# Attention with a row maximum ahead of each exponential: in each step TensorE makes the product for the maximum first, and three score buffers are counted through

## The chip, the cores and the metric

The kernel runs on one core of one Trainium2 chip. The number that counts is the device time of one launch, in microseconds (us). One more launch was recorded by the hardware profiler; durations and waits are read from that record. The engines are named as the profile names them: PE (TensorE; PEld is its weight load), DVE (VectorE), ACT (ScalarE), POOL (GpSimd) and SP (SyncE, which issues DMAs).

## The reference, cut to what matters

The input is 16 batches of 512 tokens with 128 features. A layer of attention with 16 heads is followed by a layer norm, a mixture of 8 experts (the best 2 of each token) and another layer norm. The change touches only the attention's scores:

```python
x = L0_attn_x                                   # (16, 512, 128)
zq, zk, zv = q @ V, k @ V, v @ V                # per head, rank 8
att = einsum('bhqr,bhkr->bhqk', zq, zk) / sqrt(rank)
att = softmax(att, axis=-1)                     # needs the maximum over the 512 keys of each query
y = einsum('bhqk,bhkr->bhqr', att, zv) @ U.T
x = layernorm(x + y @ Wo.T + bo)
x = layernorm(x + moe(x))                       # 8 experts, top 2, hidden 512
```

## The kernel before, in words

The program has three parts that follow each other: the attention with the routing of the tokens (some 880 us), the experts, the last layer norm. The change lies in the first.

**Bodies and steps.** The attention is a software pipeline written out by hand. One body per batch b does, on every engine, a row of 32 steps (`STEPS`). In one body the exponentials belong to batch b (`cur`), the maxima to the batch after it (`nxt`), the projections to the one after that (`proj`), the output projection, layer norm and choice of experts to the batch before (`prev`), and the token ranks to the one before that (`prev2`). Bodies 0 to 14 have both maxima and exponentials; bodies 2 to 14 have all of these jobs. Body -1 has maxima alone, body 15 exponentials alone.

**One step s**, with the names used below:

- S(s), `scores(s)`, L577: two matmuls side by side in the array that make the transposed scores of two heads (128 keys by 2x512 queries) of batch b. The row maxima are already in the stacked queries, so the result can go into the exponential at once.
- M(s), `maxima(s)`, L593: two matmuls of the same shape, scores of the next batch with the queries in the partitions, from which only the row maximum is taken.
- On ACT the exponential E(s), L677, reads S(s) out of PSUM and writes `probs`. On DVE the reduction R(s), L844, reads M(s) out of PSUM and writes `row_max`.
- After these two products PE has a third job: in an even step `av`, L555 (the products of `probs` of the two steps before with the values: four matmuls in fp32, which the profile counts as eight), in an odd step one of the small jobs in `misc`: transposes, projections, the ranks of tokens. The long ones are the projections of q (step 9, L456), of k (step 15, L474), the output projection (step 11, L462) and that of the values (step 19, L500), and the router's logits (step 27, L529). A reader of the code finds them by `s ==`.
- DVE has small jobs of its own ahead of R(s) in many steps (the choice of experts in steps 0 to 8, the layer norm in 12, routing and scaling in 18 to 22, and some more). It has none in steps 9 to 11, 15 to 17, 25 to 27 and 29.

**What sets the order.** Every engine runs its instructions in the order in which they are written; semaphores count finished instructions, and a wait holds back all that stands behind it on its engine. PE's order in a step is S(s), M(s), then `av` or `misc`.

**The ring.** `score_ps` has three buffers of two PSUM banks. The products of a body use them in turn, S(s) buffer 2s mod 3 and M(s) buffer (2s+1) mod 3. A product waits until the reader of the third product before it is done: S(s) for R(s-2) (L568), M(s) for E(s-1) (L590). The count starts again in each body, so at step 0 these rules don't hold: S(0) takes buffer 0, which M(31) of the body before had, and waits for all of its reductions (L564); M(0) waits for R(30) (L588).

**Other waits.** M(s) also waits, every eight steps, for a part of the stacks of queries and keys that SP loads from DRAM (`stack_loaded`, L584); S(0) and S(16) wait for the row maxima, which go through POOL and a DMA into the stacked queries (L574). SP loads the stacks into a buffer whose last readers are products of the batch two before (L954, L976).

Of the kernel before, what the change touches and what calls it, by code (L numbers as in the profile page):

```python
# [5 lines left out]
B, T, D = 16, 512, 128  # L6
H, R = 16, 8
E, HID = 8, 512
P = 128
# [62 lines left out]
def build_layer(nc, x, wq, bq, wk, bk, wv, bv, wo, bo, u, v, gate_w, w1, b1, w2, b2, out):  # L72
# [20 lines left out]
    with top:  # L93
# [29 lines left out]
        with att:  # L123
# [282 lines left out]
            def schedule(engine, body):  # L406
# [3 lines left out]
                for n in range(-2, B + 2):  # L410
                    body(Batch(0, n), *flags(n))

            with nc.Block() as block:  # L413
                @block.tensor
                def _(pe):
                    def body(b, cur, nxt, proj, prev, prev2):
# [143 lines left out]
                        def scores(s):  # L560
                            c = 2 * (s // GROUP) + s % 2
                            kb = s % GROUP // 2
                            if s == 0:
                                wait(pe, S["red_done"], b.count(STEPS, STEPS))  # L564
                            elif s == 1:
                                wait(pe, S["exp_done"], b.count(STEPS, 0))
                            elif nxt:
                                wait(pe, S["red_done"], n1.count(STEPS, s - 1))  # L568
                            elif s == 2:
                                wait(pe, S["red_done"], b.count(STEPS, STEPS - 1))  # L570
                            else:
                                wait(pe, S["exp_done"], b.count(STEPS, s - 2))
                            if s % (STEPS // 2) == 0:
                                pe.wait_ge(maxrow_loaded[s // (STEPS // 2)], b.count(MAX_LOADS, MAX_LOADS))  # L574
                            for a in range(2):
                                at = slice(a * ROWS, (a + 1) * ROWS)
                                last = nc.tensor.matmul(score_ps[2 * s % 3][:, a, :], k_stack[b.parity][at, c, kb * P:(kb + 1) * P],  # L577
                                                        q_stack[b.parity][at, c, :], start=True, stop=True, tile_position=(a * ROWS, 0))
                            last.then_inc(S["st_done"], 1)

                        def maxima(s):
                            c, g = divmod(s, QT)
                            if s % GROUP == 0:
                                pe.wait_ge(stack_loaded[s // GROUP], n1.count(LOADS, LOADS))  # L584
                            if not cur:
                                wait(pe, S["red_done"], n1.count(STEPS, s - 1))
                            elif s == 0:
                                wait(pe, S["red_done"], b.count(STEPS, STEPS if not prev else STEPS - 1))  # L588
                            else:
                                wait(pe, S["exp_done"], b.count(STEPS, s))  # L590
                            for a in range(2):
                                at = slice(a * ROWS, (a + 1) * ROWS)
                                last = nc.tensor.matmul(score_ps[(2 * s + 1) % 3 if cur else s % 2][:, a, :], q_stack[n1.parity][at, c, g * P:(g + 1) * P],  # L593
                                                        k_stack[n1.parity][at, c, :], start=True, stop=True, tile_position=(a * ROWS, 0))
                            last.then_inc(S["sm_done"], 1)

# [11 lines left out]
                            last.then_inc(experts_ps, 1)  # L608

                        for s in range(STEPS):  # L610
                            if cur:
                                scores(s)
                            if nxt:
                                maxima(s)
                            if idle_scores and s in EXPERT_AT:
                                transpose_expert(EXPERT_AT.index(s))
                            if s == 0 and prev:
                                av(p1, STEPS // 2 - 1)
                            elif s and s % 2 == 0 and cur:
                                av(b, s // 2 - 1)  # L620
                            misc(s)
# [4 lines left out]
                def _(act):  # L626
                    def body(b, cur, nxt, proj, prev, prev2):
# [12 lines left out]
                        for s in range(STEPS):  # L640
                            if nxt and not cur and s in EXPERT_AT:
                                copy_expert(EXPERT_AT.index(s))
                            if s == 1 and prev:
                                y_out(p1, 3)
                            if s == 6 and proj:
                                act.wait_ge(S["xt_done"], n2.count(1, 1))
                                wait(act, S["v_done"], b.count(1, 1))
                                nc.scalar.activation(x_t[n2.parity][:, :], misc_ps[:, :], ACT.Copy).then_inc(S["xt_sb"], 1)
                            if s == 8 and prev:
                                act.wait_ge(S["ynt_done"], p1.count(1, 1))  # L650
                                wait(act, S["wo_done"], p1.count(1, 0))
                                nc.scalar.activation(y_t[:, :], misc_ps[:, :], ACT.Copy).then_inc(S["ynt_sb"], 1)
                            if s == 10 and proj:
                                act.wait_ge(S["q_done"], n2.count(1, 1))
                                wait(act, S["split_done"], n1.count(2, 1))
                                nc.scalar.activation(q_f[:, :], misc_ps[:, :], ACT.Identity, bias=bq_c[:, :], scale=SCALE).then_inc(S["q_sb"], 1)  # L656
                            if s == 16 and proj:
                                act.wait_ge(S["k_done"], n2.count(1, 1))
                                wait(act, S["split_done"], n1.count(2, 2))
                                nc.scalar.activation(k_f[:, :], misc_ps[:, :], ACT.Identity, bias=bk_c[:, :]).then_inc(S["k_sb"], 1)  # L660
                            if s == 26 and prev:
                                act.wait_ge(S["x1t_done"], p1.count(1, 1))
                                wait(act, S["logits_done"], p1.count(1, 0))
                                nc.scalar.activation(x1_t[:, :], misc_ps[:, :], ACT.Copy).then_inc(S["x1t_sb"], 1)
                            if s == 30 and prev:
                                act.wait_ge(S["logits_sb"], p1.count(1, 1))
                                nc.scalar.activation(exps[:, :, :], logits[:, :, :], ACT.Exp).then_inc(S["exps_sb"], 1)
                            if s == 31 and prev:
                                act.wait_ge(S["x1_ready"], p1.count(QT, QT))
                                nc.scalar.activation(rows[p1.parity][1][:, :, 0:D], rows[p1.parity][0][:, :, 0:D], ACT.Copy).then_inc(S["copied"], 1)  # L670
                            if s > GROUP and s % GROUP == 1 and cur:
                                y_out(b, s // GROUP - 1)
                            if cur:
                                act.wait_ge(S["st_done"], b.count(STEPS, s + 1))
                                if s % 2 == 0:
                                    wait(act, S["av_done"], b.count(STEPS // 2, s // 2 - P_RING // 2 + 1))
                                nc.scalar.activation(probs[:, s % P_RING, :, :], score_ps[2 * s % 3][:, :, :], ACT.Exp).then_inc(S["exp_done"], 1)  # L677

                    schedule(act, body)

# [1 line left out]
                def _(dve):  # L682
                    def body(b, cur, nxt, proj, prev, prev2):
# [116 lines left out]
                        for s in range(STEPS):  # L800
# [39 lines left out]
                            if nxt:  # L840
                                dve.wait_ge(S["sm_done"], n1.count(STEPS, s + 1))
                                if s % (STEPS // 2) == 0:
                                    wait(dve, S["maxt_done"], b.count(2, s // (STEPS // 2) + 1))
                                nc.vector.tensor_reduce(row_max[:, s // (STEPS // 2), :, s % (STEPS // 2)],  # L844
                                                        score_ps[(2 * s + 1) % 3 if cur else s % 2][:, :, :], AX.X, ALU.max).then_inc(S["red_done"], 1)
                            if s == 13 and prev:
                                moments(p1)

# [72 lines left out]
                def _(sp):  # L921
                    def body(b, cur, nxt, proj, prev, prev2):
# [28 lines left out]
                            wait(sp, S["xt_done"], b.count(1, 1))  # L951
                            sp.dma_start(x_in[n2.parity][:, :, :], tokens(x_rows, n2)).then_inc(x_loaded[n2.parity], 16)
                        if nxt:
                            wait(sp, S["sm_done"], b.count(STEPS, STEPS))  # L954
                            stacks(n1, HG - 1)
                        if cur:
                            wait(sp, S["xbo_ready"], p1.count(1, 0))
# [360 lines left out]
```

## Time and profile before

| what | us |
|---|---|
| median of three runs (lowest, highest) | 1251.64 (1250.6, 1253.32) |
| the profiled execution | 1255.41 |
| its span, first to last instruction | 1253.7 |
| DVE busy in the span | 1008.4 (80%) |
| PE busy, by modelled ends | 1012.7 (81%) |
| ACT busy | 871.3 (69%) |

Maxima and exponentials run together from about 86 us to about 840 us of the span. Start times below are counted from the start of the span. A row of a time-ordered view is: start, duration, engine, line, operation, output and inputs, shapes, count (xN where N like ones were joined), and in square brackets the idle time ahead of it and what ended that. An engine name in a waits row is followed by what it waited for, the sum, the count and the longest.

### The profile page before, as it was taken

How to read it: one execution, taken by the hardware profiler on the slowest of the kernel's cores; microseconds unless marked ns; L12 is line 12 of the kernel's file. 1: busy time of each engine (PE TensorE's matmuls, PEld its weight loads, DVE VectorE, ACT ScalarE, POOL GpSimd, SP SyncE). 2: the span in 40 equal slices, each digit the busy share in tenths (PEclk: the TensorE clock that was granted, in tenths of full speed). 3: DMA queues.
4: the chain of work that ended last, by engine and by line, in shares of the span. 5: the costliest groups of instructions: out<-in, count | busy, mean ns of one | idle time of the engine just before them, and what ended most of it. 6: DMA issues, size and time to landing. Idle time of an engine off the chain costs nothing. (4 is left out here: it accounts for less than half of the span.)

```text
span 1253.7 us, 24536 instructions
## 1 busy us (share of the span) xinstructions
PE 1012.7 (81%) x7645; PEld 494.9 (39%) x7645; DVE 1008.4 (80%) x2267; ACT 871.3 (69%) x1049; POOL 607.5 (48%) x795
## 2 busy tenths in 40 slices
PE   3478989989899898998988989887359999999700
PEld 1132222222222222322222222222159999999700
DVE  2688899999999999998999989992546666676576
ACT  1047777777777777776777767678259999998535
POOL 1123233554344444554355434343347777777677
PEclk9989999999999999999999999999679999999955
DMA  2841342333423423334233242310122222224385
GB/s 68 264 136 52 99 131 61 103 107 85 132 62 112 142 66 106 73 115 137 60 104 113 85 127 62 92 36 27 33 71 74 67 71 69 70 68 120 112 240 162
DMA packets 146422, 122.70 MB, mean 98 GB/s; under 512 B 20584, under 2 KB 123794, under 8 KB 146336
## 3 DMA queue, kind: packets, MB, share of 16 engines
q1 hardware_dynamic: 129440, 100.49, 28.5%
q0 software_dynamic: 8448, 16.93, 3.9%
q10 hardware_dynamic: 8448, 4.20, 1.2%
q8 instruction: 46, 0.75, 0.2%
q14 instruction: 40, 0.33, 0.1%
HBM read 68.65 MB, written 52.63 MB: 97 GB/s over the span
## 5 line engine op out<-in xcount | busy, mean ns | idle before, releaser
L844 DVE TENSOR_REDUCE row_max<-score_ps 128x2 f32<-128x1024 f32 x512 | 614.1, 1217 | 56.4 <-PE score_ps L593 51.0
L677 ACT ACTIVATE probs<-score_ps 128x1024 f32<-128x1024 f32 x512 | 519.7, 1024 | 183.2 <-PE score_ps L577 176.7
L555 PE MATMUL av_ps<-probs,v_one 128*9 128x512 f32 x2048 | 271.2, 602 | 9.1 <-ACT probs L677 9.1
L577 PE MATMUL score_ps<-q_stack,k_stack 64*128 64x512 bf16 x1024 | 200.5, 390 | 58.2 <-DVE row_max L844 53.4
L593 PE MATMUL score_ps<-k_stack,q_stack 64*128 64x512 bf16 x1024 | 201.2, 390 | 47.6 <-DMA q_stack<-q_stack_d 20.0
L1107 ACT ACTIVATE w_cur<-experts 128x1156 f32 x136 | 158.2, 1165 | 42.2 <-PEq L413 21.0
L577 PEld LDWEIGHTS score_ps<-q_stack,k_stack 64*128 64x128 bf16 x1024 | 48.8, 93 | 345.0 <-DVE row_max L844 201.4
L1168 POOL DMA_INDIRECT y_d<-y_out,place x136 | 136.8, 1006 | 43.5 <-POOL y_out L1163 35.3
L914 POOL DMA_INDIRECT routed_d<-rows,slot_i x128 | 124.4, 972 | 47.9 <-issue 38.6
L1072 PE MATMUL up_ps<-xt_sb,w_cur 128*128 128x128 f32 x1088 | 145.9, 278 | 0.0
L1080 PE MATMUL down_ps<-w_cur,hidden_r 128*128 128x128 f32 x1088 | 143.4, 275 | 0.0
L1072 PEld LDWEIGHTS up_ps<-xt_sb,w_cur 128*128 128x128 f32 x1088 | 134.2, 194 | 0.4 <-DVE xt_sb L1129 0.4
L1080 PEld LDWEIGHTS down_ps<-w_cur,hidden_r 128*128 128x128 f32 x1088 | 132.3, 192 | 0.0
L1146 DVE TENSOR_TENSOR hidden<-up_ps,w_cur 128x512 f32<-128x512 f32 x136 | 94.0, 691 | 42.3 <-PE up_ps L1072 42.0
L387 POOL TENSOR_TENSOR max_parts<-neg_max,zeros 32x128 bf16<-32x128 f32 x32 | 14.3, 446 | 218.7 <-DVE neg_max L690 218.7
L387 POOL TENSOR_TENSOR q_parts<-q_f,zeros 128x512 bf16<-128x512 f32 x15 | 19.1, 1275 | 174.3 <-ACT q_f L656 174.3
L1115 ACT ACTIVATE hidden_r<-hidden 128x512 f32<-128x512 f32 x136 | 85.2, 626 | 6.9 <-DVE hidden L1146 6.1
L593 PEld LDWEIGHTS score_ps<-k_stack,q_stack 64*128 64x128 bf16 x1024 | 51.0, 95 | 95.9 <-ACT probs L677 45.5
L1163 POOL TENSOR_TENSOR y_out<-y_bias,weight 128x128 f32<-128x128 f32 x136 | 53.5, 393 | 37.7 <-DVE y_bias L1134 36.9
L555 PEld LDWEIGHTS av_ps<-probs,v_one 128*9 128x9 f32 x2048 | 30.5, 88 | 91.6 <-issue 81.2
L1134 DVE TENSOR_TENSOR y_bias<-down_ps,w_cur 128x128 f32<-128x128 f32 x136 | 39.7, 292 | 31.8 <-PE down_ps L1080 31.8
L1289 ACT ACTIVATE f_out<-f_res,f_shift,f_rstd 128x128 f32<-128x128 f32 x64 | 26.3, 482 | 42.6 <-DVE f_shift L1254 42.6
(188 smaller groups left out, 1136.4 us busy)
## 6 DMA issues: line engine op xcount, KB each, us to landing
k_stack<-k_stack_d SPq DMA_DIRECT2D x64, 256.0 KB, 5.0
q_stack<-q_stack_d SPq DMA_DIRECT2D x64, 256.0 KB, 5.9
x_rows_sb<-routed_d SPq DMA_DIRECT2D x136, 65.0 KB, 1.8
y_in<-y_d SPq DMA_DIRECT2D x32, 256.0 KB, 4.0
q_stack_d<-q_parts SPq DMA_DIRECT2D x32, 192.0 KB, 2.9
k_stack_d<-k_parts SPq DMA_DIRECT2D x32, 192.0 KB, 2.8
x_in<-L_attn_x SPq DMA_DIRECT2D x16, 256.0 KB, 6.4
q_stack_d<-q_parts SPq DMA_DIRECT2D x32, 128.0 KB, 2.5
```

What stands on the lines that cost most here:

```text
L555: last = nc.tensor.matmul(av_ps[32 * g:32 * g + V_COLS, :], v_one[n.parity][:, kb, HG * hg + g, :], probs[:, (2 * j + g // 2) % P_RING, g ...
L577: last = nc.tensor.matmul(score_ps[2 * s % 3][:, a, :], k_stack[b.parity][at, c, kb * P:(kb + 1) * P], q_stack[b.parity][at, c, :], start= ...
L593: last = nc.tensor.matmul(score_ps[(2 * s + 1) % 3 if cur else s % 2][:, a, :], q_stack[n1.parity][at, c, g * P:(g + 1) * P], k_stack[n1.p ...
L677: nc.scalar.activation(probs[:, s % P_RING, :, :], score_ps[2 * s % 3][:, :, :], ACT.Exp).then_inc(S["exp_done"], 1)
L844: nc.vector.tensor_reduce(row_max[:, s // (STEPS // 2), :, s % (STEPS // 2)], score_ps[(2 * s + 1) % 3 if cur else s % 2][:, :, :], AX.X, ...
L914: nc.gpsimd.indirect_dma_start(routed_d, bass.IndirectOffsetOnAxis(ap=slot_i[p2.parity][:, w, t:t + 1], axis=0), rows[p2.parity][w][:, t, ...
L1072: last = nc.tensor.matmul(up_ps[u % 4][:, h * P:(h + 1) * P], w_cur[u][:, h * P:(h + 1) * P], xt_sb[u % 2][:, :], start=True, stop=True)
L1080: last = nc.tensor.matmul(down_ps[u % 2][:, :], hidden_r[u % 4][:, h, :], w_cur[u][:, HID + h * D:HID + (h + 1) * D], start=(h == 0), stop ...
L1107: nc.scalar.activation(w_cur[u][:, :], experts[:, bass.ds(e, 1), :].rearrange("p a h -> p (a h)"), ACT.Copy).then_inc(M["w_copied"], 1)
L1115: nc.scalar.activation(hidden_r[u % 4][:, :, :], hidden[u % 4][:, :, :], ACT.Relu).then_inc(M["relu_out"], 1)
L1146: nc.vector.tensor_tensor(hidden[u % 4][:, :, :], up_ps[u % 4][:, :].rearrange("p (h t) -> p h t", t=P), w_cur[u][:, B1].unsqueeze(2).to_b ...
L1168: nc.gpsimd.indirect_dma_start(y_d, bass.IndirectOffsetOnAxis(ap=place[u][:, :], axis=0), y_out[u][:, :], None, bounds_check=2 * B * T - 1 ...
```

## The change

In each step PE issues M(s) first, then S(s), then `av` or `misc`. The buffers are counted over all bodies: with n = 32b + s, M has buffer 2n mod 3 and S has (2n+1) mod 3. The waits follow from that: S(s) now waits for R(s-1) instead of R(s-2), M(s) for E(s-2) instead of E(s-1), and step 0 follows the same rule as any other. DVE and ACT keep their orders and only read other buffers. Two waits of SP ahead of loads of the stacks count finished S products in place of finished M products.

```diff
+            def max_bank(b, s):
+                return score_ps[s % 2] if b.c < 0 else score_ps[2 * (b.c * STEPS + s) % 3]
+
+            def exp_bank(b, s):
+                return score_ps[(2 * (b.c * STEPS + s) + 1) % 3]
...
                         def scores(s):
-                            if s == 0:
-                                wait(pe, S["red_done"], b.count(STEPS, STEPS))
-                            elif s == 1:
-                                wait(pe, S["exp_done"], b.count(STEPS, 0))
-                            elif nxt:
-                                wait(pe, S["red_done"], n1.count(STEPS, s - 1))
-                            elif s == 2:
-                                wait(pe, S["red_done"], b.count(STEPS, STEPS - 1))
+                            at_step = b.c * STEPS + s
+                            if at_step + STEPS - 1 < B * STEPS:
+                                pe.wait_ge(S["red_done"], at_step + STEPS)
                             else:
-                                wait(pe, S["exp_done"], b.count(STEPS, s - 2))
+                                pe.wait_ge(S["exp_done"], at_step - 2)
...
                         def maxima(s):
-                            if not cur:
-                                wait(pe, S["red_done"], n1.count(STEPS, s - 1))
-                            elif s == 0:
-                                wait(pe, S["red_done"], b.count(STEPS, STEPS if not prev else STEPS - 1))
+                            at_step = b.c * STEPS + s
+                            if at_step < 2:
+                                wait(pe, S["red_done"], min(at_step + STEPS - 1, STEPS))
                             else:
-                                wait(pe, S["exp_done"], b.count(STEPS, s))
+                                pe.wait_ge(S["exp_done"], at_step - 1)
...
                         for s in range(STEPS):
+                            if nxt:
+                                maxima(s)
                             if cur:
                                 scores(s)
-                            if nxt:
-                                maxima(s)
...
                         if nxt:
-                            wait(sp, S["sm_done"], b.count(STEPS, STEPS))
+                            wait(sp, S["st_done"], b.count(STEPS, 0))
                             stacks(n1, HG - 1)
...
-                            wait(sp, S["sm_done"], n1.count(STEPS, 3 * GROUP))
+                            wait(sp, S["st_done"], b.count(STEPS, 3 * GROUP) if cur else 0)
                             stacks(n2, 2)
```

The count of R runs one batch ahead of that of S, so `at_step + STEPS` finished reductions mean R(s-1) of the same body.

The order on PE in steps 8 to 10 of a body, before. L577 is S, L593 is M, L555 is `av`, L456 the projection of q; the digits behind `score_ps` are the buffers:

```order
L577 MATMUL score_ps1<-q_stack1,k_stack1 128x512 x2
L593 MATMUL score_ps2<-k_stack0,q_stack0 128x512 x2
L555 MATMUL av_ps<-probs,v_one1 9x512 x4
L577 MATMUL score_ps0<-q_stack1,k_stack1 128x512 x2
L593 MATMUL score_ps1<-k_stack0,q_stack0 128x512 x2
L456 MATMUL misc_ps<-x_t1,wq_t 128x512
L577 MATMUL score_ps2<-q_stack1,k_stack1 128x512 x2
L593 MATMUL score_ps0<-k_stack0,q_stack0 128x512 x2
L555 MATMUL av_ps<-probs,v_one1 9x512 x4
```

The same place now; with the new lines S is L578, `av` is L561 and the projection of q is L462:

```order
L593 MATMUL score_ps1<-k_stack0,q_stack0 128x512 x2
L578 MATMUL score_ps2<-q_stack1,k_stack1 128x512 x2
L561 MATMUL av_ps<-probs,v_one1 9x512 x4
L593 MATMUL score_ps0<-k_stack0,q_stack0 128x512 x2
L578 MATMUL score_ps1<-q_stack1,k_stack1 128x512 x2
L462 MATMUL misc_ps<-x_t1,wq_t 128x512
L593 MATMUL score_ps2<-k_stack0,q_stack0 128x512 x2
L578 MATMUL score_ps0<-q_stack1,k_stack1 128x512 x2
L561 MATMUL av_ps<-probs,v_one1 9x512 x4
```

Before, S(s+1) and M(s+1) both stand behind the long job of step s; now only M(s+1) stands directly behind it, and S(s) directly ahead of it.

The order on PE from step 31 of one body over step 0 to step 1 of the next, before:

```order
L577 MATMUL score_ps2<-q_stack1,k_stack1 128x512 x2
L593 MATMUL score_ps0<-k_stack0,q_stack0 128x512 x2
L577 MATMUL score_ps0<-q_stack0,k_stack0 128x512 x2
L593 MATMUL score_ps1<-k_stack1,q_stack1 128x512 x2
L555 MATMUL av_ps<-probs,v_one1 9x512 x4
L577 MATMUL score_ps2<-q_stack0,k_stack0 128x512 x2
L593 MATMUL score_ps0<-k_stack1,q_stack1 128x512 x2
```

The same place now:

```order
L593 MATMUL score_ps2<-k_stack0,q_stack0 128x512 x2
L578 MATMUL score_ps0<-q_stack1,k_stack1 128x512 x2
L593 MATMUL score_ps1<-k_stack1,q_stack1 128x512 x2
L578 MATMUL score_ps2<-q_stack0,k_stack0 128x512 x2
L561 MATMUL av_ps<-probs,v_one1 9x512 x4
L593 MATMUL score_ps0<-k_stack1,q_stack1 128x512 x2
L578 MATMUL score_ps1<-q_stack0,k_stack0 128x512 x2
```

Before, M(31) and the next body's S(0) follow each other into the same buffer 0; now no two neighbours share one.

## Rows read from the trace of the kernel before

**Rows 1.** The page: busy time and instructions of each engine; PE and DVE.
```profile
PE 1012.7 (81%) x7645; PEld 494.9 (39%) x7645; DVE 1008.4 (80%) x2267; ACT 871.3 (69%) x1049; POOL 607.5 (48%) x795
```

**Rows 2.** Stretches of body 1, 8, 10: us; PE, PEld, DVE, ACT, POOL busy; clock, DMA, GB/s.
```profile
132.90:181.10 48.20, 44.54 (x314) 13.47 (x314) 43.97 (x61) 37.32 (x43) 15.85 (x19) 1.00 0.33 95
...
485.20:535.20 50.00, 44.68 (x332) 13.60 (x328) 47.79 (x87) 36.81 (x44) 23.00 (x27) 1.00 0.36 103
...
586.70:638.70 52.00, 46.15 (x332) 13.64 (x328) 47.84 (x88) 37.56 (x43) 23.45 (x27) 0.98 0.32 95
```

**Rows 3.** The page's costliest groups: the reductions and the exponentials.
```profile
L844 DVE TENSOR_REDUCE row_max<-score_ps 128x2 f32<-128x1024 f32 x512 | 614.1, 1217 | 56.4 <-PE score_ps L593 51.0
L677 ACT ACTIVATE probs<-score_ps 128x1024 f32<-128x1024 f32 x512 | 519.7, 1024 | 183.2 <-PE score_ps L577 176.7
```

**Rows 4.** Waits from 120 to 840 us: DVE for M, PE for the reductions.
```profile
DVE row_max L844 <- PE score_ps L593: 29.9, 68, 1.9
...
PE score_ps L577 <- DVE row_max L844: 51.1, 80, 1.6
```

**Rows 5.** PE in order of time, steps 9 to 11 and 27, 28 of body 8.
```profile
498.36 1.12 PE L456 MATMUL misc_ps<-x_t,wq_t 128*128 128x512 f32 x2
499.41 0.39 PE L577 MATMUL score_ps<-q_stack,k_stack 64*128 64x512 bf16 x2
499.64 0.38 PE L593 MATMUL score_ps<-k_stack,q_stack 64*128 64x512 bf16 x2
499.95 1.05 PE L555 MATMUL av_ps<-probs,v_one 128*9 128x512 f32 x8
500.93 0.39 PE L577 MATMUL score_ps<-q_stack,k_stack 64*128 64x512 bf16 x2
...
527.12 1.06 PE L529 MATMUL misc_ps<-gate_t,x_t 128*128 128x8 f32 x8
528.11 0.39 PE L577 MATMUL score_ps<-q_stack,k_stack 64*128 64x512 bf16 x2
```

**Rows 6.** DVE in order of time, reductions of body 8, from step 5 on.
```profile
493.58 1.22 DVE L844 TENSOR_REDUCE row_max<-score_ps 128x2 f32<-128x1024 f32 x1
...
497.61 3.68 DVE L844 TENSOR_REDUCE row_max<-score_ps 128x2 f32<-128x1024 f32 x3
501.61 1.23 DVE L844 TENSOR_REDUCE row_max<-score_ps 128x2 f32<-128x1024 f32 x1 [0.32 <-PE score_ps L593]
...
507.26 4.79 DVE L844 TENSOR_REDUCE row_max<-score_ps 128x2 f32<-128x1024 f32 x4
...
519.11 1.22 DVE L844 TENSOR_REDUCE row_max<-score_ps 128x2 f32<-128x1024 f32 x1
...
530.27 1.23 DVE L844 TENSOR_REDUCE row_max<-score_ps 128x2 f32<-128x1024 f32 x1 [0.29 <-PE score_ps L593]
```

**Rows 7.** DVE at three starts of a body: step 31, step 0, and the longest waits.
```profile
482.65 1.20 DVE L844 TENSOR_REDUCE row_max<-score_ps 128x2 f32<-128x1024 f32 x1
...
485.19 1.23 DVE L844 TENSOR_REDUCE row_max<-score_ps 128x2 f32<-128x1024 f32 x1 [1.02 <-PE score_ps L593]
...
535.24 1.23 DVE L844 TENSOR_REDUCE row_max<-score_ps 128x2 f32<-128x1024 f32 x1 [0.39 <-PE score_ps L593]
...
742.23 1.23 DVE L844 TENSOR_REDUCE row_max<-score_ps 128x2 f32<-128x1024 f32 x1 [1.20 <-PE score_ps L593]
...
792.30 1.23 DVE L844 TENSOR_REDUCE row_max<-score_ps 128x2 f32<-128x1024 f32 x1 [1.91 <-PE score_ps L593]
```

**Rows 8.** PE at three starts of a body: S(0), M(0), and `av` at 1.2 GHz.
```profile
483.91 0.39 PE L577 MATMUL score_ps<-q_stack,k_stack 64*128 64x512 bf16 x2 [1.55 <-DVE row_max L844]
484.75 0.39 PE L593 MATMUL score_ps<-k_stack,q_stack 64*128 64x512 bf16 x2 [0.46 <-DMA q_stack<-q_stack_d]
...
739.37 1.85 PE L555 MATMUL av_ps<-probs,v_one 128*9 128x512 f32 x8
...
791.87 0.39 PE L593 MATMUL score_ps<-k_stack,q_stack 64*128 64x512 bf16 x2 [1.35 <-DMA q_stack<-q_stack_d]
```

More of the change, by code:

```diff
@@ L576, in scores @@
                                 at = slice(a * ROWS, (a + 1) * ROWS)
-                                last = nc.tensor.matmul(score_ps[2 * s % 3][:, a, :], k_stack[b.parity][at, c, kb * P:(kb + 1) * P],
+                                last = nc.tensor.matmul(exp_bank(b, s)[:, a, :], k_stack[b.parity][at, c, kb * P:(kb + 1) * P],
                                                         q_stack[b.parity][at, c, :], start=True, stop=True, tile_position=(a * ROWS, 0))
@@ L584, in maxima @@
                                 pe.wait_ge(stack_loaded[s // GROUP], n1.count(LOADS, LOADS))
-                            if not cur:
-                                wait(pe, S["red_done"], n1.count(STEPS, s - 1))
-                            elif s == 0:
-                                wait(pe, S["red_done"], b.count(STEPS, STEPS if not prev else STEPS - 1))
+                            at_step = b.c * STEPS + s
+                            if at_step < 2:
+                                wait(pe, S["red_done"], min(at_step + STEPS - 1, STEPS))
                             else:
-                                wait(pe, S["exp_done"], b.count(STEPS, s))
+                                pe.wait_ge(S["exp_done"], at_step - 1)
                             for a in range(2):
                                 at = slice(a * ROWS, (a + 1) * ROWS)
-                                last = nc.tensor.matmul(score_ps[(2 * s + 1) % 3 if cur else s % 2][:, a, :], q_stack[n1.parity][at, c, g * P:(g + 1) * P],
+                                last = nc.tensor.matmul(max_bank(b, s)[:, a, :], q_stack[n1.parity][at, c, g * P:(g + 1) * P],
                                                         k_stack[n1.parity][at, c, :], start=True, stop=True, tile_position=(a * ROWS, 0))
@@ L676, in body @@
                                     wait(act, S["av_done"], b.count(STEPS // 2, s // 2 - P_RING // 2 + 1))
-                                nc.scalar.activation(probs[:, s % P_RING, :, :], score_ps[2 * s % 3][:, :, :], ACT.Exp).then_inc(S["exp_done"], 1)
+                                nc.scalar.activation(probs[:, s % P_RING, :, :], exp_bank(b, s)[:, :, :], ACT.Exp).then_inc(S["exp_done"], 1)
                     schedule(act, body)
@@ L844, in body @@
                                 nc.vector.tensor_reduce(row_max[:, s // (STEPS // 2), :, s % (STEPS // 2)],
-                                                        score_ps[(2 * s + 1) % 3 if cur else s % 2][:, :, :], AX.X, ALU.max).then_inc(S["red_done"], 1)
+                                                        max_bank(b, s)[:, :, :], AX.X, ALU.max).then_inc(S["red_done"], 1)
                             if s == 13 and prev:
```

## The prediction

> **What bounds the kernel now.** I read the page first, then the busy times of each body, then DVE and PE in order of time over one body and over the start of the next. The page gives DVE and PE about 80% each [rows 1], which says little; the stretches say more. A body of 50.0 us has 47.79 us of DVE work, one of 52.0 us has 47.84 [rows 2]: DVE works as long in both, so a body lasts as long as DVE's work and its waits. Of that work, 32 reductions of 1217 ns are 38.9 us [rows 3]; the rest are its small jobs. From 120 to 840 us DVE waits for M for 29.9 us, in 68 pieces [rows 4]: that is all that a better order can give back. PE waits for reductions for longer than that [rows 4], but those waits are slack as long as M comes in time.
>
> The 68 waits have two places. One is the start of a body. S(0) waits for R(31), M(0) stands behind S(0), and R(0) needs M(0): R(31) starts at 482.65, S(0) at 483.91, M(0) at 484.75, R(0) at 485.19, after 1.02 us of idle DVE [rows 7, 8]. Five of the 14 starts (bodies 1 to 14) cost 0.39 us, the worst 1.91 [rows 7]; all 14 add up to 11.8 us. In five of them R(1) is late too (1.20 us at 742.23 [rows 7]), together 3.8 us. So starts cost 15.6 us. The other place is the middle of a body, about three waits of 0.3 us, at steps 11, 27 and 29 [rows 6].
>
> **What goes.** M(0) no longer waits for R(31), nor stands behind S(0), so at a start M(0) can be made while R(31) runs. Late next is its stack load: M(0) waited for that at 484.75 and, the longest, 1.35 us at 791.87 [rows 8]. R(0) needs M(0) only some 0.4 us later than M(0) was asked for before, and the load, which hangs on step 24 of the body before, gains some half a us that steps 24 to 31 will lose (below). Only the two or three latest loads still show: I leave 2 us of the 15.6 and take **-13.5 us** (between -15.6, no wait left, and -8, if loads stay as late against R(0) as they are).
>
> **What comes.** S(s) now waits for R(s-1). Behind it on PE stand `av` or `misc` of step s, then M(s+1), for which DVE waits with R(s+1). So a chain runs from R(s-1) to R(s+1), with only R(s) and DVE's small jobs of two steps to cover it. For an even step, start to start:
>
> - R(s-1) starts, ends, S(s) starts: 1.26 us (482.65 to 483.91) [rows 7, 8].
> - S(s) to `av`: no row has this pair. M to `av` is 0.31 (499.64 to 499.95), S to M 0.23 (499.41 to 499.64) [rows 5]. `av` has another weight load than S, as after M: I take 0.31 and keep 0.23 for the range.
> - `av` to the next product: 0.98 (499.95 to 500.93) [rows 5].
> - M(s+1) to R(s+1): 0.44 (484.75 to 485.19) [rows 7, 8]; other places of the trace give 0.42, which I take.
>
> Sum 1.26 + 0.31 + 0.98 + 0.42 = **2.97 us** for two steps, where two bare reductions need 2.44. Before, the long job lay in PE's time of waiting for R(s-1), ahead of S(s+1), and behind the end of R(s-1) came only S and M, 0.7 us, inside the next reduction. E(s-1), for which `av` waits, ends about when `av` is reached: S(s-1) starts one reduction earlier, and 0.43 to ACT and 1.02 of work [rows 3] make it some 0.03 us late at most. ACT is no bound.
>
> Where DVE has small jobs of over 0.5 us in the two steps the chain is hidden (steps 0 to 5, 12 to 14, 18 to 21 and from 29 on, which last 3.0 us or more per pair already). It shows in three stretches, taken from body 8; "before" is start to start in [rows 6]:
>
> - Steps 5 to 11. R(5) to R(7) 2.97. From R(7) on PE itself decides, as the projection of q lies between two `av`: R(7) to S(8) 1.26, `av` 0.31, M(9) 0.98, S(9) 0.23, the projection of q 0.31, M(10) 1.05 (498.36 to 499.41 [rows 5]), S(10) 0.23, `av` 0.31, M(11) 0.98, R(11) 0.42: 6.08. Sum 9.05; before 501.61 - 493.58 = 8.03. **+1.02**.
> - Steps 14 to 17. R(14) to S(15) 1.26, the projection of k (the shape of q's) 0.31, M(16) 1.06, S(16) 0.23, `av` 0.31, M(17) 0.98, R(17) 0.42: 4.57; before three of the four reductions from 507.26, 3.60. **+0.97**.
> - Steps 21 to 29. Twice 2.97 to R(25); then R(25) to S(26) 1.26, `av` 0.31, M(27) 0.98, S(27) 0.23, the logits 0.31, M(28) 0.99 (527.12 to 528.11 [rows 5]), S(28) 0.23, `av` 0.31, M(29) 0.98, R(29) 0.42: 6.02. Sum 11.96; before 530.27 - 519.11 = 11.16. **+0.80**.
>
> That is 2.79 us a body, net of the three old waits of 0.3. Bodies 2 to 14 are 13: **+36.3 us**. In body 1 DVE has less to do (43.97 of 48.20 us [rows 2]) and its pairs last about 3 us already, through E(s) to M(s+1) to `av` to S; body 0 is like it: **+2.5 us** for both, an estimate between 0 and 2.79 each.
>
> **Cost nothing.** Body 15 has no M and keeps its rule, S(s) for E(s-3). DVE and ACT keep their orders. SP's two waits: S(31) and S(23) end within about a step of where M(31) and M(23) did, and the loads behind them serve M(24) and M(16) of a body to come, more than 15 steps away. Behind them on SP's queue stand the loads of `x_res` and the row maxima of the second half, needed by S(16): 14 steps of cover; were that gone, S(16) would wait for what is missing, at most a step of 1.5 us per body. The experts and the last layer norm are untouched.
>
> **Sum.** 1255.4 (the profiled execution) + 36.3 + 2.5 - 13.5 = 1280.7 us. The median of the runs lies 3.8 us below the profiled execution, so **1277 us**. With 0.23 for the open gap (10 places a body, 0.08 each) the middle costs 2.0 a body: 26 + 1 - 15.6 = +11, 1263. With late loads left as they are and 3.2 a body, +42 + 4 - 8 = +38, 1290. So 1263 to 1290 for this case.
>
> **Rivals.**
>
> *DVE's waits go and nothing comes* (0.11): M goes ahead of S, holds its buffer while R(s-1) runs, and DVE finds it ready. This decides if PE's work between R(s-1) and M(s+1) costs less than the chain above, under 1.0 us a body in the middle; then the starts win. The price is between the starts alone, -13.5, and all of the 29.9 us: 1222 to 1238, I say 1235. For it: at a start M and S are the whole delay [rows 8]. Against: `av` alone is 0.98 us, and the reduction that must hide S, `av` and M is 1.22. The Trainium skill ("Perfetto Trace Analysis", Optimization Strategy) would have one find the gaps on the most contended engine and make what they wait for start sooner; DVE is that engine and M what it waits for, so by that rule alone the kernel gets faster. The rows above agree at the starts of the bodies only.
>
> *The two cancel* (0.04): 1.0 to 1.2 us a body in the middle against 13.5 to 15.6 at the starts, 1249 to 1254.
>
> *The clock falls in every body* (0.06). After an idle 1.55 and 0.48 us at a start, `av` took 1.85 us instead of 1.05 at 739.37 [rows 5, 8], the clock at 1.2 in place of 2.4 GHz, and R(1) came 1.20 late [rows 7]. If each of 13 bodies met that once more, with `av` (+0.8) and S, M around it (+0.2 each, two or three pairs) all in the chain, it is 2 us a body: 1277 + 26 = 1303. Against: the idle of PE at the starts, which came ahead of each such fall, shrinks, and within bodies PE's longest wait by the new order is about 1 us (steps 12, 18, 20). The granted clock of body 8 is 1.00, with such shorter waits in it [rows 2]. The Trainium skill ("TensorE: Matmul & The Clock Gate", A second HAM failure mode: psum-queue depth-cycling) tells of a kernel that turned through PSUM banks with small idles of PE and lost time to the clock going down and up; body 8 does not show that, body 10, at 0.97, has it at its start alone.
>
> *M(0) now heads PE's queue and a late stack load holds S(0) too*: inside the -8 end above, not apart.
>
> **Chances.** The forecast's case 0.79, faster 0.11, cancelling 0.04, the clock 0.06. From these, with 0.2% (2.5 us) as what a measurement can tell: faster 0.11, same 0.04, slower 0.85. The range for 8 in 10 runs from 1256, the low end of the case with some room, to 1297, which takes in half of the clock's case.
>
> **What would show it.** Right: PE's waits for DVE's reductions ahead of S grow, and DVE waits for M at steps 7, 9, 11, 16, 17, 23, 25, 27 and 29, by 0.1 to 0.9 us, never at 13 or 19; bodies of 52 to 53 us that differ less; R(0) without a wait at most starts; DVE's busy time as before. Wrong: a DVE without waits at steps 9 and 25, or S starting ahead of the end of R(s-1); then the chain is not what I think. If `av` to M takes less than 0.98 when S stands ahead of `av`, the middle is mis-sized.

## The result, and the profile after

| | before | after |
|---|---|---|
| median of the runs (lowest, highest), us | 1251.15 (1248.87, 1254.46), 8 runs | 1290.5 (1289.07, 1293.36), 8 runs |
| the profiled execution, its span, us | 1255.41, 1253.7 | 1288.66, 1286.9 |

The changed kernel is slower: ratio 1.0313, 95% interval 1.0296 to 1.033. The span grew by 33.2 us. The medians differ by more, 39.35 us, as the profiled execution of before lies 4.3 us above its median and that of after 1.8 below.

The page of after, the lines that answer to [rows 1] and [rows 3]:

```profile
PE 1027.9 (80%) x7645; PEld 509.4 (40%) x7645; DVE 1016.9 (79%) x2267; ACT 876.4 (68%) x1049; POOL 606.9 (47%) x795
...
L844 DVE TENSOR_REDUCE row_max<-score_ps 128x2 f32<-128x1024 f32 x512 | 617.7, 1218 | 81.2 <-PE score_ps L593 76.3
```

The shares of PE and DVE hardly moved. The time is in the idle column: the reductions' wait for M rose from 51.0 to 76.3 us. The waits of after from 120 to 840 us, as in [rows 4], DVE's first:

```profile
DVE row_max L844 <- PE score_ps L593: 50.3, 110, 0.7
...
PE score_ps L578 <- DVE row_max L844: 66.9, 150, 1.1
...
PE score_ps L593 <- DMA q_stack<-q_stack_d: 5.4, 10, 1.3
```

There are more waits (110 for 68) and no long ones (0.7 us for 1.9). Now one body, by stretch, as in [rows 2]:

```profile
504.40:557.50 53.10, 46.37 (x328) 14.77 (x328) 48.55 (x89) 37.85 (x44) 23.45 (x28) 1.00 0.34 95
```

Nearly every full body is 53.1 us long; before they were 50.1 to 52.7. The granted clock in it is 1.00. DVE's work in it is 0.76 us more than in [rows 2]. DVE's reductions in this body answer to [rows 6]:

```profile
504.67 1.22 DVE L844 TENSOR_REDUCE row_max<-score_ps 128x2 f32<-128x1024 f32 x1
...
513.09 1.22 DVE L844 TENSOR_REDUCE row_max<-score_ps 128x2 f32<-128x1024 f32 x1
...
516.10 1.23 DVE L844 TENSOR_REDUCE row_max<-score_ps 128x2 f32<-128x1024 f32 x1
...
517.34 1.22 DVE L844 TENSOR_REDUCE row_max<-score_ps 128x2 f32<-128x1024 f32 x1
519.12 1.23 DVE L844 TENSOR_REDUCE row_max<-score_ps 128x2 f32<-128x1024 f32 x1 [0.55 <-PE score_ps L593]
520.71 1.23 DVE L844 TENSOR_REDUCE row_max<-score_ps 128x2 f32<-128x1024 f32 x1 [0.37 <-PE score_ps L593]
522.22 1.23 DVE L844 TENSOR_REDUCE row_max<-score_ps 128x2 f32<-128x1024 f32 x1 [0.29 <-PE score_ps L593]
...
528.05 2.40 DVE L844 TENSOR_REDUCE row_max<-score_ps 128x2 f32<-128x1024 f32 x2
531.13 1.23 DVE L844 TENSOR_REDUCE row_max<-score_ps 128x2 f32<-128x1024 f32 x1 [0.68 <-PE score_ps L593]
532.64 1.23 DVE L844 TENSOR_REDUCE row_max<-score_ps 128x2 f32<-128x1024 f32 x1 [0.29 <-PE score_ps L593]
...
541.19 1.22 DVE L844 TENSOR_REDUCE row_max<-score_ps 128x2 f32<-128x1024 f32 x1
...
547.21 2.36 DVE L844 TENSOR_REDUCE row_max<-score_ps 128x2 f32<-128x1024 f32 x2 [0.47 <-PE score_ps L593]
550.22 1.23 DVE L844 TENSOR_REDUCE row_max<-score_ps 128x2 f32<-128x1024 f32 x1 [0.66 <-PE score_ps L593]
...
553.26 1.23 DVE L844 TENSOR_REDUCE row_max<-score_ps 128x2 f32<-128x1024 f32 x1 [0.29 <-PE score_ps L593]
...
557.76 1.22 DVE L844 TENSOR_REDUCE row_max<-score_ps 128x2 f32<-128x1024 f32 x1
```

These are R(0), R(5), R(7), R(8) to R(11), R(14) with R(15), R(16), R(17), R(21), R(25) with R(26), R(27), R(29) and R(0) of the next body. That last R(0) waits for nothing, unlike those of [rows 7]. What PE does ahead of R(9), in order of time:

```profile
516.80 0.39 PE L593 MATMUL score_ps<-k_stack,q_stack 64*128 64x512 bf16 x2
517.39 0.39 PE L578 MATMUL score_ps<-q_stack,k_stack 64*128 64x512 bf16 x2 [0.20 <-DVE row_max L844]
517.71 1.04 PE L561 MATMUL av_ps<-probs,v_one 128*9 128x512 f32 x8
518.68 0.39 PE L593 MATMUL score_ps<-k_stack,q_stack 64*128 64x512 bf16 x2
```

S(8) (517.39) waits for the end of R(7), which began at 516.10 and lasts 1.23; `av` follows 0.32 later, M(9) 0.97 behind that, R(9) at 519.12 0.44 behind M(9). Meanwhile DVE had R(8) alone, done at 518.56. These four lines show the chain of the prediction.

To compare all runs with few numbers, two intervals are used: from the negation of the row maxima (`neg_max`, DVE) at step 2 to that at step 24 of the same body, and from step 24 to step 2 of the next. The first holds the middle of a body, the second its start. Means over bodies 2 to 14 and over the 14 starts, with each run's ratio to the kernel before. That kernel was timed again beside each group of runs, with medians from 1251.15 to 1254.27 us, and each ratio is to the one beside it:

| run | median us | ratio (95%) | 2 to 24 | 24 to 2 |
|---|---|---|---|---|
| before | 1251.15 | 1 | 35.15 | 15.56 |
| after | 1290.5 | 1.0313 (1.0296 to 1.033) | 37.84 | 15.16 |
| e9, job behind M(s+1) | 1286.55 | 1.0268 (1.0236 to 1.0299) | 37.44 | 15.27 |
| e10, e9 and R first | 1268.8 | 1.0133 (1.0114 to 1.0151) | 35.09 | 16.27 |
| e13, e10 and two more edits | 1225.14 | 0.9771 (0.974 to 0.9803) | 34.40 | 14.08 |
| e11, after, half columns | 1262.28 | 1.0079 (1.0062 to 1.0096) | 36.78 | 14.90 |
| e12, before, half columns | 1242.16 | 0.9892 (0.9858 to 0.9926) | 34.89 | 15.35 |
| e2, order alone | 1295.84 | 1.0329 (1.0296 to 1.0361) | 37.85 | 15.56 |
| e1, ring alone | 1249.53 | 0.9968 (0.9949 to 0.9988) | 35.16 | 15.24 |
| e5, after, scaling at 19 | 1285.47 | 1.0268 (1.0252 to 1.0284) | 37.46 | 15.31 |
| e8, e1, loads, scaling at 19 | 1235.57 | 0.9867 (0.9852 to 0.9882) | 34.97 | 14.31 |
| e14, e8 with scaling at 20 | 1226.2 | 0.9773 (0.9744 to 0.9803) | 34.45 | 14.08 |

The loss of the change is mostly in the middle (+2.69 us a body). The second interval became 0.40 shorter, though it also holds steps 24 to 29, which took 0.69 longer: the start itself gained more than that.

### The profile page after: what moved, and what is told of

It is laid out like the page before. It is cut to its first block and busy times, and to the rows that moved or that the text cites. A ratio compares the mean times of both kernels' runs of the same rounds, so it can differ in the third digit from the quotient of the medians.

```text
span 1286.9 us, 24536 instructions
## 1 busy us (share of the span) xinstructions
PE 1027.9 (80%) x7645; PEld 509.4 (40%) x7645; DVE 1016.9 (79%) x2267; ACT 876.4 (68%) x1049; POOL 606.9 (47%) x795
## 5 line engine op out<-in xcount | busy, mean ns | idle before, releaser
L844 DVE TENSOR_REDUCE row_max<-score_ps 128x2 f32<-128x1024 f32 x512 | 617.7, 1218 | 81.2 <-PE score_ps L593 76.3
L561 PE MATMUL av_ps<-probs,v_one 128*9 128x512 f32 x2048 | 268.6, 596 | 9.1 <-ACT probs L677 9.1
L578 PE MATMUL score_ps<-q_stack,k_stack 64*128 64x512 bf16 x1024 | 197.7, 384 | 96.8 <-DVE row_max L844 74.6
L593 PE MATMUL score_ps<-k_stack,q_stack 64*128 64x512 bf16 x1024 | 203.6, 395 | 31.6 <-DMA q_stack<-q_stack_d 23.2
L593 PEld LDWEIGHTS score_ps<-k_stack,q_stack 64*128 64x128 bf16 x1024 | 49.3, 93 | 302.4 <-issue 251.2
L578 PEld LDWEIGHTS score_ps<-q_stack,k_stack 64*128 64x128 bf16 x1024 | 49.0, 93 | 203.1 <-DVE row_max L844 179.3
L1134 DVE TENSOR_TENSOR y_bias<-down_ps,w_cur 128x128 f32<-128x128 f32 x136 | 39.7, 292 | 31.6 <-PE down_ps L1080 31.6
L561 PEld LDWEIGHTS av_ps<-probs,v_one 128*9 128x9 f32 x2048 | 30.6, 89 | 76.8 <-issue 49.1
```

The costliest lines, as they stand in the source:

```text
L561: last = nc.tensor.matmul(av_ps[32 * g:32 * g + V_COLS, :], v_one[n.parity][:, kb, HG * hg + g, :], probs[:, (2 * j + g // 2) % P_RING, g ...
L578: last = nc.tensor.matmul(exp_bank(b, s)[:, a, :], k_stack[b.parity][at, c, kb * P:(kb + 1) * P], q_stack[b.parity][at, c, :], start=True, ...
L593: last = nc.tensor.matmul(max_bank(b, s)[:, a, :], q_stack[n1.parity][at, c, g * P:(g + 1) * P], k_stack[n1.parity][at, c, :], start=True, ...
```

## The experiments

Theory A: since S(s) waits for R(s-1), whatever PE does between S(s) and M(s+1) lies in a chain that DVE waits for. Rival B: the wait for R(s-1) costs by itself, or the order does so in another way.

**e9: the third job behind M(s+1).**

```diff
+                        if nxt:
+                            maxima(0)
                         for s in range(STEPS):
-                            if nxt:
-                                maxima(s)
                             if cur:
                                 scores(s)
+                            if nxt and s + 1 < STEPS:
+                                maxima(s + 1)
```

> The changed kernel with one edit: the step's third job (the values' product or the odd steps' small job) stands behind M(s+1) instead of ahead of it. Order of the products, ring and waits are those of the changed kernel. Theory A (the loss is the third job lying inside the chain R(s-1), S(s), job, M(s+1), R(s+1)): the chain shrinks from 2.97 to about 1.26 + 0.23 + 0.42 = 1.9 us, less than two reductions, so the middle loses nothing and the starts keep their gain: 1231 us (1224 to 1242). Rival B (S waiting for R(s-1), one reduction later than before, costs by itself, whatever stands behind it): no better than 1280. Rival C (other buffers or clock): no better than 1280.

Measured: 1286.55 us; a miss. DVE's waits from 120 to 840 us:

```profile
DVE res L706 <- PE misc_ps L468: 19.6, 14, 1.4
DVE top_logit L734 <- PE misc_ps L535: 16.5, 13, 1.3
DVE row_max L846 <- PE score_ps L593: 9.9, 33, 0.5
DVE slot L782 <- PE misc_ps L493: 9.1, 12, 0.8
```

The wait for M fell from 50.3 to 9.9 us, and the output projection, the logits and the token ranks, now behind M, came late in its place. So A has to be put wider: the wait for R(s-1) takes one reduction of PE's lead, and what stands last behind S(s) is late, M or the job.

**e10: e9, and DVE makes R(s) ahead of its small jobs of step s.** The block of the reduction moves up in DVE's step; nothing else.

> The changed kernel with the third job behind M(s+1), as in the run before, and in addition DVE makes R(s) ahead of its small jobs of step s, so that a late projection no longer holds up a reduction. Theory A (S(s) waits for R(s-1), which leaves PE less than one reduction of lead, and whatever stands behind S comes late for DVE): both things that came late are now given slack, the waits of DVE for M fall from 81 to under 30 us and those for the projections (1.27 us before the logits, 1.40 before the residual, 0.76 before the slots, per body) to under 1 us a body, 1230 to 1255 us. Theory B (the wait for R(s-1) costs by itself, whatever stands behind it): 1280 us or more.

Measured: 1268.8 us, between the two ranges. The intervals tell which part is which: 35.09 us from 2 to 24, the middle of the kernel before, though S(s) waits for R(s-1) as in the changed kernel. So B falls in the middle. The starts rose to 16.27 us, and of DVE's waits for M, 39.7 us from 120 to 840, some 25 stand ahead of R(0). PE's waits from 120 to 840 us:

```profile
PE score_ps L578 <- DVE row_max L807: 42.7, 85, 1.2
PE score_ps L593 <- DMA q_stack<-q_stack_d: 26.7, 13, 2.8
```

M(0) waits for its stack's load, at 13 starts. With bodies of 53.1 us the load was in time for R(0); once the middle is fast again it is late.

**e13: e10, SP's loads of the next stacks ahead of its load of the maxima, the scaled output two steps later.**

```diff
-SCALE_AT = 18
+SCALE_AT = 20
...
-                        if nxt:
-                            max_rows(n1, 0)
                         if proj:
                             sp.wait_ge(S["parts_stored"], n2.count(16 * STORES, 16 * STORES))
                             stacks(n2, 0)
                             stacks(n2, 1)
+                        if nxt:
+                            max_rows(n1, 0)
+                        if proj:
```

> The changed kernel with the third job behind M(s+1), R(s) ahead of DVE's small jobs, SP's loads of the next stacks ahead of its load of the maxima, and the scaled output two steps later, where POOL's four sums in a row have ended. The run with the first two edits has 35.18 us between the maxima's negations of steps 2 and 24, as the kernel before has (35.23), and 15.5 to 17.4 us from 24 to 2, where M(0) waits up to 2.8 us for a stack's load. Theory A (with the jobs moved the order costs nothing; what is left is the late load): 14.3 us from 24 to 2 in every body, and 0.3 to 0.8 us less from 2 to 24, so 1232 us (1226 to 1240). Rival (the wait for R(s-1) costs by itself, and the load only hid it): 1250 us or more.

Measured: 1225.14 us, just under the range; 14.06 us at nearly every start. The waits that are left from 120 to 840 us, DVE for M and PE for R:

```profile
DVE row_max L807 <- PE score_ps L593: 15.1, 53, 0.4
...
PE score_ps L578 <- DVE row_max L807: 21.7, 44, 1.3
```

Read with care: S(s), M(s+1), job is the old sequence with the maxima one step ahead, and DVE's reductions are one step ahead of its small jobs too. So the run does not show that M ahead of S is free. With e14 below, which has the old order and 34.45 us in the middle for 34.40 here, it shows that no cost is left once no job stands between S and M and DVE makes R(s) first.

**e3, e4: two of `av`'s four column groups left out**, after and before (half of the values' products are missing).

> The changed kernel with half of the values' products left out (two of the four matmuls of each; the heads left out read a constant, so the result is not the attention). Theory A: the job between S and M falls from 0.98 to about 0.5 us, the chain to 2.5 us, which is hidden behind two reductions and a small job; DVE's waits at steps 7, 9, 23, 25, 27 and 29 go, those at 16 and 10 behind the long projections stay in part: 1240 us (1232 to 1252), some 50 us less. Rival B: DVE still waits, 1275 or more.

> The kernel before with the same half of the values' products left out. Theory A: the third job is not in the chain here, so only the old waits of 0.3 us at steps 11, 27 and 29 can go, 0.9 us in 13 bodies, and perhaps a part of the first two bodies: 1238 us (1230 to 1246), a quarter of what the same cut gives in the changed kernel.

Measured: 1289.27 (ratio 1.0289, 1.0248 to 1.033) and 1248.08 us (0.9957, 0.9936 to 0.9977); both miss A's ranges. They give no verdict on A, as the job did not get shorter; PE of e3 in order of time:

```profile
513.70 1.03 PE L561 MATMUL av_ps<-probs,v_one 128*9 128x512 f32 x4
```

Four matmuls of two groups take what eight of four groups took (1.04 above): the groups lie side by side.

**e11, e12: `av` over half of the columns**, after and before.

```diff
-  last = nc.tensor.matmul(av_ps[32 * g:32 * g + V_COLS, :], ...
-          probs[:, (2 * j + g // 2) % P_RING, g % 2, :], ...
+  last = nc.tensor.matmul(av_ps[32 * g:32 * g + V_COLS, 0:T // 2], ...
+          probs[:, (2 * j + g // 2) % P_RING, g % 2, 0:T // 2], ...
```

> The changed kernel with the values' products for 256 of the 512 columns (the other half of the output of attention is a constant). The job between S(s) and M(s+1) at even steps falls from 0.98 to about 0.55 us, so the chain from R(s-1) to R(s+1) from 2.97 to about 2.5 us. Theory A: DVE's waits for M fall from 81 us to under 45, and the time to 1245 to 1262 us (the odd steps' projections stay). Theory B (the order costs in another way than by the job's length): 1275 us or more.

> The kernel before with the values' products for 256 of the 512 columns (the other half of the output of attention is a constant), the control for the same edit of the changed kernel (1262.3 us against 1290.5). Theory A (in the old order the job does not stand in DVE's chain, whose middle is 35.23 us by its own work): 35.2 us from step 2 to 24 as before, 1243 to 1254 us in all. Rival (the job's length bounds the old order too): 1225 to 1235 us.

Measured: 1262.28 and 1242.16 us. Now the dose is there; PE of e11:

```profile
518.09 0.62 PE L561 MATMUL av_ps<-probs,v_one 128*9 128x256 f32 x8
518.64 0.39 PE L593 MATMUL score_ps<-k_stack,q_stack 64*128 64x512 bf16 x2
```

0.55 us from `av` to M in place of 0.97. The change costs some 20 us with the short job (1262.28 - 1242.16; by the two ratios, 23) and 39 with the long one, so the job's length is in the cost, as A has it. e11 lies 0.3 us above A's range and far below B's, with 20.3 us of PE's waits for the late load in it (14 times); DVE's waits for M in the whole run fell from 76.3 to 50.0 us, not under 45. e12 lies just under A's range. The granted clock was lower in both (0.94 and 0.92 over the span, against 0.96 after and 0.95 before), most of all at the starts, so the middle says more than the time: from 2 to 24 the cost goes from 2.69 to 1.89 us. What is left fits the projections in the odd steps, which stay.

**e1: the ring alone**, in the old order.

> The kernel before, order S then M kept, with the ring alone counted through over the bodies: S(s) waits for R(s-2), M(s) for E(s-1), at step 0 too. Theory A: the middle stays as before; the starts lose the wait of S(0) for R(31), but M(0) still waits for its stack load where that is late, so 4 to 10 us are gained: 1244 us (1238 to 1249). Rival C (the ring counted through is what costs): about 1285.

Measured: 1249.53 us, 0.5 above the range. The starts fell by 0.32 us each; M(0) came to wait for its load for 18.6 us at 12 starts (4.6 at 7 before, both from 120 to 860 us).

**e2: the order alone**, the ring begun anew in each batch.

> The change without the counting through: M(s) ahead of S(s), the ring begun anew with each batch. The prediction gave the counting 13.5 us of gain at the starts. Theory A (it is worth that in the new order): 1300 us (1296 to 1306), with 0.5 to 1.2 us more than the changed kernel's 15.12 from step 24 to step 2. Rival (it is worth no more than the 4 us that it gave in the old order): 1291 to 1296 us.

Measured: 1295.84 us. The starts are 0.40 us longer than after's; 14 of them are 5.6 us. That is under theory A's 0.5, and the time is at the upper end of the rival's: the counting through is worth 4 us in the old order (e1, 0.3%) and 5 to 6 in the new. (The ratios of e2 and after overlap; the intervals tell them apart.)

**e5: the scaled output one step later, in the changed kernel.** `SCALE_AT` 19 for 18.

> The changed kernel with the scaled output one step later (SCALE_AT 19 for 18). Its first product on DVE takes 1.42 us in the changed kernel and ends 0.09 us after a k_parts sum of POOL's, 1.15 us in the kernel before, against 0.34 us alone. Theory A (DVE's instruction is held until POOL's ends): 0.34 us at the new place, 0.8 to 1.1 us a body less on DVE, of which the wait for M behind it gives part back: 1276 to 1284 us. Rival (the instruction is slow for its own operands): still above 1 us, 1288 to 1291 us.

Measured: 1285.47 us, 5 us less and not 6 to 14. The first product (L719) at step 19, with POOL's sum of that time ahead of it:

```profile
533.69 1.16 POOL L393 TENSOR_TENSOR k_parts<-rest,k_parts 128x512 bf16<-128x512 f32 x1
...
533.81 1.12 DVE L719 TENSOR_SCALAR rows<-res,mean_var,rstd 128x128 f32<-128x128 f32 x1
```

The product met POOL's next sum and ended 0.08 us behind it (534.93 and 534.85). As it still took over 1 us, this run alone does not part the theory from its rival; e14 does.

**e8: the old order, with ring, loads ahead and scaling at 19. e14: the same at 20.**

> The kernel before with the ring of score buffers counted over the batch boundaries in the old order (S, then M), the loads of the next stacks issued ahead of the load of the maxima, and the scaled output one step later. Theory A: the starts lose nothing (the ring), the stacks land early (so no 1.2 us wait for a load at a start), and the 1.15 us product falls to 0.34: 1233 us (1228 to 1242). Rival (what is taken from DVE at one place comes back as a wait for M at the next): 1244 to 1250 us.

> The kernel before with the ring counted through, the loads of the next stacks ahead, and the scaled output two steps later (the run with one step later took 1235.6 us, its first product 0.96 us: it was held to the end of POOL's next sum). Two steps later POOL's four sums are over: the product takes 0.34 us, 0.62 us less in each of 14 bodies, about 8.7 us if DVE bounds the middle: 1227 us (1225 to 1232). Rival (the product is long at its own first place): 1235 us.

Measured: 1235.57 and 1226.2 us, both in theory A's ranges, though e8's product fell only to 0.96 us and not to 0.34. From e1 to e8 the starts lost 0.94 us each (the loads) and the middle 0.19, about the product's fall from 1.16 to 0.96. At step 20 POOL's four sums are over. The end of the last one and the first product of a body of e14:

```profile
502.01 1.17 POOL L393 TENSOR_TENSOR k_parts<-rest,k_parts 128x512 bf16<-128x512 f32 x1
...
504.40 0.34 DVE L719 TENSOR_SCALAR rows<-res,mean_var,rstd 128x128 f32<-128x128 f32 x1
```

None of e14's 64 scaling products takes over 0.38 us, so the product was not slow for its own operands. e14 and e13 can't be told apart; both beat the kernel before by 2.3%.

## Why the prediction was right or wrong, point by point

- **The chain: right.** 1.29 + 0.32 + 0.97 + 0.44 measured at steps 7 to 9, against 1.26 + 0.31 + 0.98 + 0.42. The open gap from S to `av` was the value taken, not 0.23. Shown by e9 to e12: with a shorter job the cost falls, with the job out from between S and M most of the waits for M go, and with R(s) ahead of DVE's small jobs too, the middle is that of before.
- **The three stretches: right, slightly short.** In the body shown, steps 5 to 11 took 9.13 us (522.22 - 513.09; predicted 9.05), 14 to 17 4.59 (4.57), 21 to 29 12.07 (11.96). Before, 14 to 17 took 3.56 and not 3.60, as the last of the four reductions from 507.26 starts at 510.82. DVE waits at 9, 11, 16, 17, 25, 27 and 29 as said, not at 13 or 19, and at 10, which was not named. At 7 and 23 the waits are too short for the view (0.12 and 0.09 us), but R(5) to R(7) takes 3.01 us (513.09 to 516.10), the length of the chain.
- **"Where DVE has small jobs the chain is hidden": this step failed.** From R(0) to R(29) the body shown became 3.51 us longer (553.26 - 504.67, against 530.27 - 485.19), not 2.79. Of the 0.72, 0.25 is in the three stretches and 0.04 ahead of step 5. 0.17 lies from step 11 to 14, where the output projection ends late and DVE's layer norm waits for it. 0.26 lies from step 17 to 21, in the first product of the scaled output; the product and POOL's sum in order of time, first in after, then in before:

```profile
534.11 1.42 DVE L719 TENSOR_SCALAR rows<-res,mean_var,rstd 128x128 f32<-128x128 f32 x1
...
534.16 1.28 POOL L391 TENSOR_TENSOR k_parts<-rest,zeros 128x512 bf16<-128x512 f32 x1
```

```profile
512.08 1.27 POOL L391 TENSOR_TENSOR k_parts<-rest,zeros 128x512 bf16<-128x512 f32 x1
...
512.29 1.15 DVE L719 TENSOR_SCALAR rows<-res,mean_var,rstd 128x128 f32<-128x128 f32 x1
```

  The product ends 0.09 us behind POOL's sum in both; the change moved it against POOL, so that it now lasts through nearly the whole sum. "DVE's busy time as before" was wrong too, by 0.76 us a body: 0.27 is this product, and some 0.4 is that the records of two reductions in a row overlap (2.36 us for two at 547.21, and not 2.45), while one that waits overlaps with nothing. Over bodies 2 to 14, from R(2) to R(29), the middles grew by 44.4 us and not 36.3, 8.1 more.
- **Bodies 0 and 1: too low.** Up to R(29) they grew by 5.0 us, not by 2.5.
- **The starts: right, near the far end of the bounds.** From R(29) to R(2) of the next body the 14 starts became 15.0 us shorter in all, 1.5 more than the value taken. R(0) still waits at two of them (0.07 and 0.47 us), and R(1) at one (0.66). Why, was only half seen. The order alone, without the counting, took off 9.4 of the 15.0 (e2 against before), and the counting the other 5.6. In after M(0) still waits for its load at 10 starts, for 5.4 us, but R(0) does not: M(0) is asked for earlier, and steps 24 to 29, over which the load comes, last 0.69 us longer. The longer steps count for much: e10, with M(0) as early but short bodies, has late loads at 13 starts; what share each has was not measured. And 3.5 us of the 15.6 were waits of R(1) at the starts of bodies 5, 6, 10 and 13, where the granted clock from 24 to 2 was 0.90 to 0.92; in after it is 1.00 at all 14 starts. (Waits of 0.39 us stand at six starts, not five; body 10's clock in [rows 2] is 0.98, not 0.97. Neither changes the sum.)
- **The sum.** The terms came out 8.1, 2.5 and -1.5 us off, 9.1 together, and the stretch behind R(29) of body 14, which the sum had at nothing, was 1.1 us shorter, so 8.0 is left: the span grew by 33.2, not 25.3. The rest of the 13.5 us between 1277 and 1290.5 is the step from the profiled execution to the median: 3.8 was taken off, while after's profiled execution lies 1.8 below its median. One execution of before carried its own luck at the starts (14.83 to 17.47 us from 24 to 2); after has little of that (15.07 to 15.63). So 1290.5 lies just above the end of the forecast's own case, 1290; that the range went on to 1297 was for a fall of the clock that did not come, and there the range was lucky.
- **The rivals.** Faster and cancelling fell. The clock did not fall: it was granted at 1.00 from 2 to 24 in each of bodies 1 to 14, and at all 14 starts. The Trainium skill ("Perfetto Trace Analysis", Optimization Strategy) has one make start sooner what the most contended engine waits for. Here M did start sooner within its own step, but later against R, and DVE's waits for it rose from 29.9 to 50.3 us; the trace agrees with the rule only where sooner is counted from R.

What stays open: whether R(s) ahead of DVE's small jobs would have been enough by itself, with the job left between S and M, as that was not run; why the second interval of e14 is 0.23 us shorter than e8's (it lies between steps 24 and 29, 6.97 us for 7.21, and not at the start, 7.82 us from R(29) to R(2) in both); and the 0.1 us or so by which the two long stretches exceeded their sums. The loads ahead were not run in the old order without the later scaling; their share is read from the intervals alone.

## What to carry to other kernels

When products share a ring of buffers, swapping two of them in the queue changes not only which is early but which reader each waits for: write down, for every product, whose end it waits for and what stands between it and the next product that this reader needs. A long job belongs where the queue would otherwise wait for that reader, not between that wait and the reader's next product; and who needs the job has to have slack as well (e9). And a wait that disappears at one place may have been hiding a transfer: measure it again once the body is short.

## What the runs showed of the hardware

DVE's scaling product, which takes 0.34 us alone, took 0.96 to 1.43 us once in each of bodies 2 to 13 of before, after, e5, e8 and e10, and ended 0.08 or 0.09 us behind a sum of POOL's each time. In e13 and e14 POOL is idle beside it, and it takes 0.34. The profile shows it as busy time, not as a wait. In after it is recorded 0.05 us ahead of the sum that it then outlasts (534.11 and 534.16). The Trainium skill ("SBUF — State Buffer", Who interferes with whom) has a port pair that VectorE and GpSimd share, which one instruction holds to its end while the other is blocked, and counts `tensor_scalar` among those that can take it; the traces agree, 1.42 against 0.34 us. Reductions that ran beside POOL's sums kept their 1.2 us (1.20 to 1.23 in before).

Half of `av`'s column groups took as long as all (1.03 and 1.04 us); half of its columns took 0.62.
